# Sharing a block's low-part subtraction between VectorE and GpSimd

## The edit

VectorE subtracts the first 1536 columns of every block, GpSimd the last 512, each in one instruction that waits for the high part and for a free `a_low` buffer. GpSimd's stands at the end of what it does for the unit. TensorE, before its matmuls with `a_low`, and SyncE, before it loads over the raw slot, wait for both.

```diff
+SHARE = 3 * BLK // 4
...
+        pool_unit = sem("pool_unit")
...
             if LOADS[unit].split:
                 eng.wait_ge(dve_unit, SPLIT_NO[unit] + 1)
+                eng.wait_ge(pool_unit, SPLIT_NO[unit] + 1)
...
                 for e in EPILOGUES:
                     if e.normed and unit == e.start + (GRU_AT if e.p == L1 else STATS_AT):
                         reciprocal_std(norm_no(e))
+                if unit in SPLIT_NO:
+                    s = SPLIT_NO[unit]
+                    pool.wait_ge(act_unit, s + 1)
+                    wait(pool, pe_unit, s - LOW + 1)
+                    nc.gpsimd.tensor_tensor(a_low[:, s % LOW, SHARE:], slot(unit)[:, SHARE:],
+                                            a_high[:, s % HIGH, SHARE:].bitcast(F32), ALU.subtract).then_inc(pool_unit, 1)
...
                 dve.wait_ge(act_unit, s + 1)
                 wait(dve, pe_unit, s - LOW + 1)
-                nc.vector.tensor_tensor(a_low[:, s % LOW, :], slot(unit), a_high[:, s % HIGH, :].bitcast(F32),
-                                        ALU.subtract).then_inc(dve_unit, 1)
+                nc.vector.tensor_tensor(a_low[:, s % LOW, :SHARE], slot(unit)[:, :SHARE],
+                                        a_high[:, s % HIGH, :SHARE].bitcast(F32), ALU.subtract).then_inc(dve_unit, 1)
...
                 pe.wait_ge(dve_unit, s + 1)
+                pe.wait_ge(pool_unit, s + 1)
```

## The computation

```python
h = relu(layernorm(x)); x = x + (D^-1/2 (A + I) D^-1/2 @ h) @ W0.T + b0        # D = row sums of A + I
h = relu(layernorm(x)); x = x + gru(relu((A @ h) @ Wmsg.T + bmsg), h)
h = relu(layernorm(x)); x = x + (A / rowsum) @ h @ W_in + (A.T / colsum) @ h @ W_out
h = relu(layernorm(x)); x = x + relu((inv_deg * A') @ h @ W3.T + b3)           # A' = alpha A + (1 - alpha) I
```

## Baseline

| | before |
|---|---|
| median of 3 runs | 1160.19 us (1159.04 to 1162.98) |
| profiled execution: time, span | 1162.74 us, 1160.8 us |
| TensorE matmul | 1064.5 us busy (92%), 4632 instructions |
| VectorE | 865.7 us busy (75%), 996 instructions |
| ScalarE | 717.8 us busy (62%), 1108 instructions |
| GpSimd | 159.3 us busy (14%), 113 instructions |
| TensorE granted clock, mean | 0.983 |
| longest waits of TensorE's weight load and matmul for `a_low` of VectorE (L951) | 36.8 us in 36 waits, 23.2 us in 27 |
| VectorE busy, 300 to 400 us | 97.23 us |

### Profiler output for the unedited kernel

The page is one execution under the profiler, slowest core; times in us unless marked ns, Lnnn a source line. Parts: engine busy times, 40 slices in busy tenths (PEclk is TensorE's granted clock), DMA queues, the critical chain, the costliest instruction groups (busy, mean ns, idle before and its releaser), DMA issues.

```text
span 1160.8 us, 13037 instructions
## 1 busy us (share of the span) xinstructions
PE 1064.5 (92%) x4632; PEld 819.5 (71%) x4632; DVE 865.7 (75%) x996; ACT 717.8 (62%) x1108; POOL 159.3 (14%) x113
## 2 busy tenths in 40 slices
PE   0498899999987989999999999999999999999998
PEld 0255576666665766777777788877878888887776
DVE  4466867887999858766657898686766666659997
ACT  4676765567688947664555676665655555546553
POOL 1113012323355101000011111011010101001000
PEclk9998988999999999999999999999999999999999
DMA  9999996987476957665555798796968685859884
GB/s 386 398 421 408 355 363 272 346 302 290 182 258 250 350 193 254 248 232 209 217 211 205 283 357 325 288 349 228 362 216 328 242 318 210 322 206 342 306 328 153
DMA packets 47151, 334.09 MB, mean 288 GB/s; under 512 B 5360, under 2 KB 5616, under 8 KB 6896
## 3 DMA queue, kind: packets, MB, share of 16 engines
q1 hardware_dynamic: 47088, 333.28, 76.6%
HBM read 331.16 MB, written 2.10 MB: 287 GB/s over the span
## 4 chain that ended last, share of the span: by engine, by line
PE 64%; DVE 15%; issue 10%; ACT 4%; DMA 3%; POOL 3%; SPq 0%; DVEq 0%; ACTq 0%; POOLq 0%
PE acc L1052 35%; PE acc L1081 18%; DVE a_low L951 8%; ACT a_high L704 2%; DMA raw<-a_rows 2%; PE PB L989 2%; DMA early<-a_cols 2%; ACT a_high L708 1%; PE G L1073 1%; PE G L1068 1%; DVE stats L721 1%; POOL scale L553 1%; DVE x L861 1%; DVE rpart L945 1%; POOL raw L559 1%
## 5 line engine op out<-in xcount | busy, mean ns | idle before, releaser
L951 DVE TENSOR_TENSOR a_low<-raw,a_high 128x2048 fp32r<-128x2048 f32 x251 | 571.1, 2290 | 222.1 <-PE acc L1081 166.9
L1052 PE MATMUL acc<-a_high,h_high 128*128 128x512 f32 x1240 | 505.2, 407 | 53.2 <-ACT a_high L704 46.0
L708 ACT CAST a_high<-raw 128x2048 fp32r<-128x2048 f32 x207 | 393.4, 1911 | 246.9 <-PE acc L1081 221.0
L1052 PE MATMUL acc<-a_high,h_low 128*128 128x512 f32 x1240 | 491.0, 396 | 0.0
L1081 PE MATMUL acc<-a_low,h_high 128*128 128x512 f32 x1240 | 331.9, 395 | 23.2 <-DVE a_low L951 23.2
L1052 PEld LDWEIGHTS acc<-a_high,h_high 128*128 128x128 f32 x1240 | 236.2, 191 | 110.8 <-issue 46.3
L1081 PEld LDWEIGHTS acc<-a_low,h_high 128*128 128x128 f32 x1240 | 232.6, 190 | 86.7 <-DVE a_low L951 36.8
L1052 PEld LDWEIGHTS acc<-a_high,h_low 128*128 128x128 f32 x1240 | 236.8, 191 | 53.2 <-issue 5.3
L544 POOL TENSOR_TENSOR veps<-veps,mhalf 128x4 f32<-128x4 f32 x32 | 73.8, 2307 | 775.9 <-DVE veps L730 775.9
L704 ACT ACTIVATE a_high<-raw 128x512 fp32r<-128x512 f32 x176 | 108.5, 619 | 13.3 <-PE acc L1081 9.9
L951 DVE TENSOR_TENSOR a_low<-early,a_high 128x2048 fp32r<-128x2048 f32 x26 | 59.4, 2292 | 22.1 <-ACT a_high L704 13.7
(11 more groups left out here) (108 smaller groups left out, 657.4 us busy)
## 6 DMA issues: line engine op xcount, KB each, us to landing
raw<-a_rows SPq DMA_DIRECT2D x187, 1024.0 KB, 5.2
raw<-a_cols SPq DMA_DIRECT2D x86, 1024.0 KB, 6.1
early<-a_rows SPq DMA_DIRECT2D x26, 1024.0 KB, 6.6
early<-a_cols SPq DMA_DIRECT2D x14, 1024.0 KB, 15.4
out<-x SPq DMA_DIRECT2D x8, 256.0 KB, 6.5
x<-x_in SPq DMA_DIRECT2D x1, 1792.0 KB, 25.4
par<-params SPq DMA_DIRECT2D x1, 707.5 KB, 8.7
x<-x_in SPq DMA_DIRECT2D x1, 256.0 KB, 9.7
```

The source lines that it names most:

```text
L708: nc.scalar.copy(a_high[:, s % HIGH, :], slot(unit)).then_inc(act_unit, 1)
L951: nc.vector.tensor_tensor(a_low[:, s % LOW, :], slot(unit), a_high[:, s % HIGH, :].bitcast(F32), ALU.subtract).then_inc(dve_unit, 1)
L1052: nc.tensor.matmul(bank(r.bank), part[:, at.j * JB + b, :], a_high[:, s % HIGH, bass.ts(b, GC)], start=unit == r.first and b == 0 and part ...
```

## Forecast, written ahead of the run

TensorE, 92% busy, was taken to pace the kernel. From 1160 us, the forecast added 55 for turns, 45 for norms and 15 for diagonal blocks, less 15 gain: 1260 us, range 1200 to 1335.

## Timing with the edit

Run time went up by 4.1%.

The changed kernel takes 1208.97 us (median of 4 runs, 1208.28 to 1209.15) against 1160.86 us for the kernel before in the same comparison: ratio 1.041 (95% interval 1.039 to 1.043), 48 us slower. Its profiled execution took 1208.91 us, its span is 1207.1 us at a mean granted TensorE clock of 0.971 (before 0.983).

A forecast was written before the change was run, and what follows sets the result against it.

The forecast's parts named there:

- the two engines take turns: On each block, VectorE's and GpSimd's subtracts start together but run one after the other: 1.72 plus about 1.16 us.
- turns of 2.88 us pace the one-product blocks: Shares in turn exceed TensorE's 2.76 us, before VectorE's other work: 0.1 to 0.5 us on some 190 blocks, say 55 us.
- the diagonal adds: At 8 diagonal blocks the add stands behind the previous block's share, ScalarE's high part behind it: 2 us each, 15 us.
- the gain: 0.57 us less VectorE work a block helps mainly from 300 to 400 us: at most 37 us, probably 15 us.
- spread its other work evenly: VectorE's work besides its share of the low part was taken as an average of 0.85 us a block.
- the share comes late at the norms: In 24 later-layer norms GpSimd's share stands behind a pow and a multiply: some 2 us late each, 45 us.
- strongest way to the other side: Subtracts overlap, low part ready in about 1.7 us, its waits mostly go: about 1135 us; faster by over 0.3%: 5%.

## Afterwards

### Why the direction was right and the size too large

**The main cause.** The change made the kernel 48 us slower (1160.9 to 1209.0 us) because VectorE and GpSimd take turns when both subtract: without turns, with VectorE's share made from one input in SBUF (the subtraction left out of it), the same order took 1133.4 us. The larger part of the loss, 26 us, comes through the order on GpSimd: its new share of the low part stood in its in-order queue behind the pow and the multiply of a norm, while these waited their turn against VectorE's subtracts. At a norm in the middle of the third layer the low part was ready 4.7 us behind the statistics instead of 2.3, TensorE idled 3.07 us instead of 1.29, and its clock fell to half for about 6 us. Putting the share ahead of the norm's pow, and nothing else, brought 1182.9 us. Cutting the share from 512 columns to 32 and leaving its place brought only 1203.5 us. For these 26 us both conditions are needed: without turns the kernel took 1133.4 us in the bad order and 1132.7 in the good one. The other 21 us are turns that the better order leaves, mostly where VectorE is busiest.

**That the two engines take turns: right.** The forecast read it from GpSimd's bias add, 1.30 us in one row and 3.10 beside a subtract. It called VectorE quiet in the first, but a reduction with one input ran on VectorE there (53.58 to 55.86 us), so the row showed already that one input doesn't take turns. After the change the share took 1.30 us at its shortest and 2.86 beside VectorE's 1.72, and VectorE's mean was 2.02 us where a subtract without a turn took 1.71. The Trainium skill, "SBUF — State Buffer", section "Who interferes with whom", says that a VectorE instruction with two inputs in SBUF contends with a GpSimd instruction that reads SBUF, and that one with at most one such input, outside the two-port modes, does not. The traces here agree on both: 2.25 us as GpSimd's mean against the two-input subtract, 1.32 us against the one-input reduction.

**That turns of 2.88 us pace the one-product blocks, for 55 us: the term that failed.** Together with the diagonal adds (15 us) and less the gain (15 us) it stood for a net 55 us; with the share ahead of the norms 21 us were left (1182.9 against 1161.5 us). The loss doesn't come on some 190 blocks alike. From the sixth to the seventeenth norm (208 to 437 us of the kernel before) 57 one-product blocks took 14 us more than before, and the last 32 blocks 3 us more; in the 386 us of the third layer it was 2 us. Why is in part argued. In the third layer of the changed kernel TensorE waited for no low part between two norms (none from 842 to 899 us around one pair of them), and GpSimd was idle before its share until TensorE freed a buffer. The sum of the two shares, 2.88 us, was only 0.12 above TensorE's own 2.76 us for 12 matmuls; two low-part buffers may carry that over a short run, and two-product blocks, at some 5.4 us, may refill them. Where the loss stands there are none of these, and VectorE has more else to do: the forecast had spread its other work evenly, 0.85 us a block, but in the kernel before it was 1.47 us a block up to 400 us (120.4 us on 82 blocks) and 0.59 us from there on (114.8 us on 195). With everything of GpSimd but the diagonal add behind its share, 512 columns for GpSimd took 1178.8 us and 32 columns 1181.2. That is a balance: the long turns cost 5 us more up to the seventeenth norm and 3 us more at the end, and 9 us less in the third layer.

**That the share comes late at the norms: right in kind, too large.** 2 us at each of 24 norms, 45 us, was forecast; moving the share ahead of all 24 gave back 26 us. The last eight cost 2.6 us each, more than forecast. The GRU layer's norms cost little: between those at 436.9 and 588.3 us of the kernel before the time by which the changed kernel ran behind grew only from 16.0 to 17.5 us.

**The diagonal and first-layer pieces, 15 us: not settled.** Moving the share ahead of the first layer's norms, degrees and bias adds changed 1182.9 to 1178.8 us. With the order as good as it was made, 18 us over the kernel before remained. They go away with the turns (1132.7 us without them). How much of them the diagonal adds make was not isolated: these kept their place ahead of the share in every run, and four of the eight stand in the stretch that lost most, 208 to 437 us.

**The gain, 15 us: too small, and hidden.** Taking work off VectorE is worth up to 28 us when nothing contends, 1161.5 to 1133.4 us; the kernel before had some turns of its own, whose end is in that number. The forecast's strongest way to the other side, with overlapping subtracts, was 1135 us, and the run without turns is that case. Inside the change all of it was given back: 26 us by the order and 50 us by the turns under the better order (1182.9 against 1132.7 us), less a gain of 29 us (1161.5 to 1132.7), are the 48.

**The clock was not in the sum.** 12 of the 46 us of span are the same matmuls at a lower granted clock (0.971 against 0.983). With the share ahead of the norm TensorE's busy time returned from 1076.6 to 1063.3 us.

The forecast of 1260 us (1200 to 1335) thus had the direction, and 100 us of loss where 48 came. Of the excess of 52 us, 34 lie in the turns, the diagonal adds and the gain taken together (55 forecast, 21 measured) and the rest in the norms (45 against 26).

### What to carry to other kernels

Before giving a piece of every block to an engine that is mostly idle, look at what that engine does in order at the rare units: the piece becomes late by all of it, however small the piece, so put it ahead of work whose results are needed only units later. Read tiny instructions of GpSimd in the trace (here a pow over four columns, 1.0 or 3.0 us) as a sign of turns taken against VectorE. A serial sum that is just over the pacing engine's time per block cost almost nothing in the stretch with slower blocks between (2 us in 386), and 14 us on 57 blocks in a row where VectorE had most other work; so read it stage by stage, and ask whether the pacing engine waits there. Look at the stages too before calling two variants equal: 512 and 32 columns came to about the same total with 5 us more in one stretch and 9 us less in another.

### What was not expected of the hardware

- A GpSimd instruction over 4 columns waits out a whole two-input instruction of VectorE: the pow took 1.01 us with the one-input reduction beside it, 2.44 with a subtract of 1536 columns and 2.95 with one of 2016.
- VectorE started its next subtract without a break (two in 3.42 us, as long as two alone) while GpSimd's pow was still under way, and the multiply behind it, 0.20 us alone, took 0.78 and ended with that subtract. So a row of small GpSimd instructions can wait for one VectorE instruction each.
- One wait of 3.07 us of TensorE was followed by the 1.2 GHz level from 840 to 846 us, where 6 matmuls went in 2 us and not 10: a stall that cost about as much again after its end. At the next norm a wait of the same 3.07 us was followed by a shorter drop (0.71 from 900 to 902 us, 0.50 to 904, 0.94 to 906).
